# Output product in split parts, early loads, and the first self attention and experts in one phase

## The chip, the cores and the metric

The kernel runs on one core of a Trainium2 chip. The metric is device time in microseconds of one launch; the kernel before was timed three times, and one more execution of it was profiled. Times in the rows below are microseconds from the start of the profiled span.

Five engines work side by side, each with its own instruction queue, and meet at semaphores: TensorE (PE, with its weight loads as PEld), VectorE (DVE), ScalarE (ACT), GpSimd (POOL), and SyncE (SP), which here issues transfers.

## The reference, cut to what matters

Tokens `x` are 32 x 64 = 2048 rows of 256. Six residual blocks follow each other; the change touches the first three.

```
x = x + cross_attention_0(ctx_1024, ln(x))   # 16 heads of 64, softmax, out @ Wout
x = x + self_attention_0(ln(x))              # elu(q)+1, elu(k)+1, linear attention, gated
                                             # feed forward (682 wide), two layer norms
x = x + experts_0(ln(x))                     # 8 experts, gelu, top-p router with capacity
x = x + cross_attention_1(ln(x), ctx_1024)
x = x + self_attention_1(ln(x))
x = x + experts_1(ln(x))
```

The router of `experts_0`: probabilities `softmax(xn @ gate_w.T)`; for each token the experts in falling order until their sum reaches 0.9; of each expert's candidates the 256 best (the capacity) are kept. The output is the sum over the kept experts of probability times `gelu(xn @ w1.T) @ w2.T`.

## The kernel before, in words

`x_sb` holds all tokens on chip as 16 tiles of 128 rows. The phases follow one another; each is a block with its own semaphores, which are cleared between phases.

Most fp32 products are made from split parts: each operand is kept as a rounded part ("hi", fp32r) and the remainder ("lo"), and `split_matmul` (L112, records at L116, L117, L119) adds hi x hi, lo x hi and hi x lo. `remainder` (L124) makes a lo part. A product that is left in plain fp32 shows as two records.

**Cross attention** (`cross_attention_0`, tiles named x_). 128 slots of about 6.4 us in bodies of 8, four bodies to a loop. A slot handles two blocks of keys: scores (L336), softmax on ScalarE and VectorE, transposes of the weights (L324), values (L411, L414). Every second slot ends a unit (64 of them) with `add_out` (L383): it multiplies `o_T` by a slice of Wout in plain fp32, and VectorE adds the result to `x_sb` (L647). VectorE's order in a slot is written out by hand in `slot`: the remainders of e_T, maxima, normalisation, then in even slots the norm of a context tile and the remainder of qk (for the scores of the next unit), in odd slots the remainder of the turned tile, the addition, statistics, and in every fourth the remainder of the Wq slice. ScalarE makes the hi parts. SP loads slices of Wq, Wk, Wv and Wout ahead.

**Self attention** (`self_attention_0`, tiles s_). SP issues 16 transfers of weights and gains at its start; VectorE casts the hi parts of the feed-forward weights (L1055), GpSimd makes the lo parts. Then four rounds of four tiles. While round i is in the feed forward (turn_z, six gate products `gate_up(i, 0..5)`, `down`), the attention of round i + 1 (turn_x, queries_keys L1093, values L1100, weights L1110, weigh L1118) is put between the gate products. VectorE ends round i with the second layer norm (`finish`, L99, L102), GpSimd adds it to `x_sb` (`add_out`, L908). GpSimd also makes the lo parts of the gated products (`rest_of_h`), which `down` waits for, and reciprocal roots (`invert`, L108, L109).

```
for i in rounds:                       # TensorE's order
    turn_z(i); turn_x(i + 1); gate_up(i, 0); gate_up(i, 1); queries_keys(i + 1)
    gate_up(i, 2); gate_up(i, 3); values(i + 1); gate_up(i, 4); weights(i + 1)
    gate_up(i, 5); weigh(i + 1); down(i)
```

**Experts** (`experts_0`, tiles m_). First `norm_logits` for the four rounds: statistics and norm (L91) on VectorE, transposes (L1536) and logits (L1550, plain fp32) on TensorE, copies on ScalarE, lo parts on GpSimd. Then `route_0`: GpSimd's masks (`route["gpsimd"]`, L1638 to L1663), an exponential (L1667), VectorE's choice up to `q` (L1719 to L1734), the turn of q (L1672) and its spread (L1682) on TensorE, and a search in 8 digits for each expert's limit (L1746, L1747). Meanwhile TensorE does `up` and `down` products of the first four experts, whose outputs are kept unscaled (`early`). GpSimd splits the expert weights (`split_w`, four pieces an expert) and makes lo parts of the hidden tiles. Experts 4 to 7 are scaled and added when the scores are known, with the kept ones between.

Of the kernel before, what the change touches and what calls it, by code (L numbers as in the profile page):

```python
# [14 lines left out]
P = 128  # L16
# [138 lines left out]
def cross_attention_0(nc, a, k, x_sb):  # L155
# [6 lines left out]
    with ctx:  # L162
# [26 lines left out]
        u_T, o_T = sb("u_T", [P, C, 2, 2, P]), sb("o_T", [P, 2, P])  # L189
# [31 lines left out]
        e_T_mm, e_T_hi, e_T_lo, u_mm, u_sb, o_mm, o_sb, y_mm, y_added = (sem(n) for n in ("e_T_mm", "e_T_hi_sb", "e_T_lo_sb", "u_mm", "u_sb", "o_mm", "o_sb", "y_mm", "y_added"))  # L221
        dve_step, pool_step = sem("dve_step"), sem("pool_step")
# [18 lines left out]
        with nc.Block() as block:  # L241

            @block.sync
            def _(sp):
# [18 lines left out]
                def body(gg, jj):  # L263
                    tile, kk, j = 4 * (LOOP * gg + jj) + FIRST, 2 * (LOOP * gg + jj), LOOP * gg + jj
                    begins = isinstance(j, int) and j == 0
                    for half in range(2):
# [9 lines left out]
                        if not (begins and half == 0):  # L276
                            passes(y_mm, 2 * (kk + half))
                            load_w(wo, 3, 2 * jj + half, wo_loaded)
# [36 lines left out]
                sp.wait_ge(wk_loaded, 16 * (1 + loads))  # L315
                sp.wait_ge(moved, 64 * (STEPS // BODY))

            @block.tensor
            def _(pe):
# [154 lines left out]
            def _(act):  # L474
# [18 lines left out]
                def store_o(U):  # L493
                    act.wait_ge(o_mm, U + 1)
                    nc.scalar.copy(o_T[:, :, :].rearrange("p r n -> p (r n)"), o_ps).then_inc(o_sb, 1)
# [5 lines left out]
                def slot(gg, m):  # L501
# [14 lines left out]
                    else:  # L516
# [9 lines left out]
                        nc.scalar.copy(rows(0, at), hat[:, at % 2, :]).then_inc(rows_hi, 1)  # L526
                        if m % 4 == 3:
# [49 lines left out]
            def _(dve):  # L577
# [21 lines left out]

                def tile_stats(i, par):  # L600
# [11 lines left out]
                def slot(gg, m):  # L612
# [10 lines left out]
                    if m % 2 == 0:  # L623
                        tile_norm(i, at % 2)
                        rest_of_qk(BODY * LOOP // 2 * gg + m // 2 + 1)
                        if t == 0:
# [13 lines left out]
                    else:  # L640
                        dve.wait_ge(hat_hi, i + 1)
                        remainder(nc.vector, turned(1, at), tile_ps.rearrange("p (c n) -> p c n", c=C), turned(0, at)).then_inc(hat_lo, 1)
                        if not (begins and m < 3):
# [3 lines left out]
                            nc.vector.tensor_tensor(y_tile, y_tile, y_ps, ALU.add).then_inc(y_added, 1)  # L647
                        tile_stats(i + 1, (at + 1) % 2)
# [67 lines left out]
                with dve.Fori(1, STEPS // (BODY * LOOP)) as gg:  # L716
                    step.start(before + per * gg)
                    for m in range(BODY * LOOP):
                        slot(gg, m)
                dve.wait_ge(y_mm, UNITS)  # L720
# [88 lines left out]
G4 = 4  # L809
# [9 lines left out]
def self_attention_0(nc, a, k, x_sb):  # L819
# [3 lines left out]
    with ctx:  # L823
# [3 lines left out]
        def parts(name, shape):  # L827

            return sb(name + "_hi", shape, F32R), sb(name + "_lo", shape, F32R)
# [4 lines left out]
        wqkv, wg, wu = sb("wqkv", [P, C, 3 * D]), sb("wg", [P, C, FFN]), sb("wu", [P, C, FFN])  # L834
        wd = sb("wd", [P, FC, D])
        w_gu = parts("w_gu", [P, 2, C, FC * P])
        w_down = parts("w_down", [P, FC, D])
        bqk = sb("bqk", [P, 4])
        bg, bu = sb("bg", [P, FC]), sb("bu", [P, FC])
        bv, bd, g1, b1, g2, b2 = (sb(n, [P, D]) for n in ("bv", "bd", "g1", "b1", "g2", "b2"))  # L840
        same_batch = sb("same_batch", [P, P])
        xh, xT = sb("xh", [P, G4, D]), sb("xT", [P, C, N4])
        ex, pos, phi = sb("ex", [P, 4, N4]), sb("pos", [P, 4, N4]), sb("phi", [P, 4, N4])
        v = sb("v", [P, G4, D + 1])
        att = sb("att", [P, G4, P])
        den, y = sb("den", [P, G4]), sb("y", [P, G4, D])
        z, zb, zT = sb("z", [P, G4, D]), sb("zb", [P, G4, D]), parts("zT", [P, C, N4])
# [379 lines left out]

        sem.clear()

# [1633 lines left out]
```

## Time and profile before

| | |
|---|---|
| median of three runs | 1917.83 us (1914.47 to 1919.18) |
| the profiled execution, its own time | 1923.1 us |
| its span, first to last instruction | 1921.4 us |
| mean granted TensorE clock | 0.935 |
| busy in the span: PE, DVE, ACT, POOL | 1726.2, 1265.2, 844.2, 554.8 us |
| cross attention 0 | about 0 to 874 us |
| self attention 0 | about 875 to 1103 us |
| experts 0 | about 1106 to 1352 us |

The busy time of an engine is the union of its instructions; the clock is the share of full speed that TensorE was granted. The last lines are read from the names of the tiles in the trace.

### The profile page before, as it was taken

What the parts mean: (1) busy time and instruction counts of PE and PEld (TensorE: products, weight loads), DVE (VectorE), ACT (ScalarE), POOL (GpSimd) and SP (SyncE); (2) the same over time, 40 slices, a digit from 0 to 9 for tenths busy, and PEclk for the clock granted to TensorE, in tenths of its full rate; (3) what the DMA queues carried; (4) which work ended last, traced back from release to release, by engine and by line L of the source; (5) the groups of instructions that cost most, each with busy time, mean ns of one, the idle gap of its engine ahead of it and who ended that gap; (6) DMA issues with size and microseconds to landing.
All of it is one profiled execution on the core that took longest, in us unless ns stands there. A gap on an engine that the chain in (4) does not pass through costs nothing. (4 is left out here: it accounts for less than half of the span.)

```text
span 1921.4 us, 36896 instructions
## 1 busy us (share of the span) xinstructions
PE 1726.2 (90%) x12461; PEld 1493.1 (78%) x12462; DVE 1265.2 (66%) x3223; ACT 844.2 (44%) x1945; POOL 554.8 (29%) x622
## 2 busy tenths in 40 slices
PE   4999999999999999996899678899797899858997
PEld 3999999998999899994677568889553456557997
DVE  7888888887888788885466456446444488852332
ACT  3666665655566566662443134444232233312232
POOL 4111111111111111113233374465211455412332
PEclk8999999999999999997899869999899799958999
DMA  4121212211122112212000010000651400081110
GB/s 127 45 62 61 61 59 61 56 56 49 56 59 61 40 60 61 62 59 80 1 0 0 0 45 5 18 23 0 195 173 37 168 1 0 0 285 40 54 50 26
DMA packets 84561, 110.45 MB, mean 57 GB/s; under 512 B 10188, under 2 KB 62455, under 8 KB 84281
## 3 DMA queue, kind: packets, MB, share of 16 engines
q1 hardware_dynamic: 80746, 99.58, 16.6%
q0 software_dynamic: 2944, 8.13, 1.4%
q8 instruction: 87, 1.43, 0.3%
q10 hardware_dynamic: 720, 0.79, 0.1%
q14 instruction: 64, 0.52, 0.1%
HBM read 97.46 MB, written 7.21 MB: 54 GB/s over the span
## 5 line engine op out<-in xcount | busy, mean ns | idle before, releaser
L108 POOL TENSOR_SCALAR x_rstd<-x_mv 128x1 f32<-128x1 f32 (+1 forms) x71 | 19.4, 274 | 668.7 <-DVE x_mv L84 668.5
L477 ACT CAST x_e_T_hi<-x_e_T_ps 128x384 fp32r<-128x384 f32 x256 | 110.5, 483 | 230.5 <-PE x_e_T_ps L324 230.4
L124 DVE TENSOR_TENSOR x_e_T_lo<-x_e_T_ps,x_e_T_hi 128x384 fp32r<-128x384 f32 x256 | 130.8, 552 | 75.4 <-ACT x_e_T_hi L477 74.3
L485 ACT ACTIVATE x_e<-x_s_ps,x_neg_max 128x320 f32<-128x320 f32 x258 | 136.2, 528 | 92.3 <-DVE x_neg_max L586 88.2
L336 PE MATMUL x_s_ps<-x_xn_T_hi,x_qk_hi 128*128 128x320 f32 x516 | 172.6, 334 | 4.1 <-DVE x_qk_lo L124 4.1
L336 PE MATMUL x_s_ps<-x_xn_T_hi,x_qk_lo 128*128 128x320 f32 x516 | 161.4, 313 | 0.0
L336 PE MATMUL x_s_ps<-x_xn_T_lo,x_qk_hi 128*128 128x320 f32 x516 | 161.2, 312 | 0.0
L411 PE MATMUL x_u_ps<-x_e_T_hi,x_xn_hi 128*128 128x256 f32 x512 | 151.0, 317 | 0.0
L586 DVE TENSOR_REDUCE x_neg_max<-x_s_ps 128x1 f32<-128x320 f32 x258 | 125.4, 486 | 23.1 <-PE x_s_ps L336 21.8
L411 PE MATMUL x_u_ps<-x_e_T_hi,x_xn_lo 128*128 128x256 f32 x512 | 132.4, 281 | 0.0
L2650 ACT ACTIVATE m_xT<-m_bank,m_b 128x128 f32 x184 | 50.1, 384 | 148.1 <-PE m_bank L2598 148.1
L324 PE MATMUL x_e_T_ps<-ident,x_p 128*128 128x128 f32 x768 | 106.5, 275 | 8.4 <-issue 8.4
L124 POOL TENSOR_TENSOR m_h_lo<-m_h_raw,m_h_hi 128x1024 fp32r<-128x1024 f32 x32 | 81.4, 2546 | 93.8 <-ACT m_h_hi L1381 93.8
L592 DVE TENSOR_SCALAR x_p<-x_e,x_share 128x320 f32<-128x320 f32 x258 | 100.6, 390 | 9.1
L411 PEld LDWEIGHTS x_u_ps<-x_e_T_hi,x_xn_hi 128*128 128x128 f32 x512 | 96.6, 189 | 12.5 <-issue 10.8
L336 PEld LDWEIGHTS x_s_ps<-x_xn_T_hi,x_qk_hi 128*128 128x128 f32 x516 | 98.9, 192 | 4.4 <-issue 4.4
L411 PE MATMUL x_u_ps<-x_e_T_lo,x_xn_hi 128*128 128x256 f32 x512 | 102.1, 281 | 0.0
L336 PEld LDWEIGHTS x_s_ps<-x_xn_T_lo,x_qk_hi 128*128 128x128 f32 x516 | 99.3, 192 | 0.0
L336 PEld LDWEIGHTS x_s_ps<-x_xn_T_hi,x_qk_lo 128*128 128x128 f32 x516 | 98.7, 191 | 0.0
L411 PEld LDWEIGHTS x_u_ps<-x_e_T_hi,x_xn_lo 128*128 128x128 f32 x512 | 96.9, 189 | 1.6
L2214 POOL TENSOR_TENSOR s_k_diag<-s_qk_T,s_own 128x512 f32<-128x512 f32 x68 | 77.3, 1168 | 67.3 <-PE s_bank L2358 56.7
L324 PEld LDWEIGHTS x_e_T_ps<-ident,x_p 128*128 128x128 f32 x768 | 87.8, 141 | 9.4 <-issue 9.2
(446 smaller groups left out, 4948.0 us busy)
## 6 DMA issues: line engine op xcount, KB each, us to landing
m_w<-L_ffn_W SPq DMA_DIRECT2D x16, 1024.0 KB, 15.5
x_wq_raw<-w SPq DMA_DIRECT2D x34, 256.0 KB, 3.4
x_raw<-ctx SPq DMA_DIRECT2D x66, 128.0 KB, 2.1
x_wv<-w SPq DMA_DIRECT2D x32, 256.0 KB, 3.0
x_wo<-w SPq DMA_DIRECT2D x32, 256.0 KB, 2.6
x_wk<-w SPq DMA_DIRECT2D x32, 256.0 KB, 2.8
x_keys_T<-ctx_T SPq DMA_DIRECT2D x4, 2048.0 KB, 10.0
x_rows<-ctx SPq DMA_DIRECT2D x4, 2048.0 KB, 15.8
```

Source lines behind the costliest of these rows:

```text
L108: step.wait(nc.gpsimd.tensor_scalar(rstd[:, 0:n], mv[:, 0:n, 1], EPS, 1.0, ALU.add, ALU.mult))
L124: return eng.tensor_tensor(lo, x, hi.bitcast(F32), ALU.subtract)
L324: last = nc.tensor.transpose(e_T_ps[:, h, P * c:P * (c + 1)], p[:, h, P * c:P * (c + 1)], ident[:, :])
L336: last = nc.tensor.matmul(s_ps[:, h, 0:ALLK], qk[w_part][:, h, c, m % 2, :], xn_T[k_part][:, g, b, c, :], start=c == at == 0, stop=c == C ...
L411: nc.tensor.matmul(dst, xn[w_part][:, g, b, c, cols], e_T[e_part][:, c, :, :].rearrange("p h n -> p (h n)"), start=at == 0, stop=False)
L477: nc.scalar.copy(e_T[0][:, :, h, :], e_T_ps[:, h, 0:3 * P].rearrange("p (c n) -> p c n", c=3)).then_inc(e_T_hi, 1)
L485: nc.scalar.activation(e[:, h, :], s_ps[:, h, 0:ALLK], ACT.Exp, bias=neg_max[:, h:h + 1], accum_out=total[:, h:h + 1]).then_inc(exp_ready, 1)
L586: nc.vector.tensor_reduce(neg_max[:, h:h + 1], s_ps[:, h, 0:ALLK], X, ALU.max, negate=True).then_inc(max_ready, 1)
L592: nc.vector.tensor_scalar(p[:, h, 0:ALLK], e[:, h, :], share[:, h:h + 1], None, ALU.mult)
L2214: last = nc.gpsimd.tensor_tensor(k_diag[:, j % 2, b, half, :, :], keys.unsqueeze(1).to_broadcast([P, HALF, S]), own[:, :].unsqueeze(2).to_ ...
L2650: last = nc.scalar.activation(h_T[:, bass.ds(j % 2, 1), f, :].rearrange("p h n -> p (h n)"), bank[1 + f // 4][:, P * (f % 4):P * (f % 4 + ...
```

## The change

**The output product in parts.** `o_T` and the slice of Wout get hi and lo parts, and `add_out` becomes a `split_matmul`. New work: a cast of 128x512 on ScalarE and a remainder of 128x512 on VectorE in every fourth slot (`split_wo_hi` and the remainder behind the addition), a remainder of 128x256 on VectorE in every even slot (`rest_of_o`).

**The weights early.** The self attention's 16 transfers are issued on SP during the cross attention, behind the last load of x and ahead of the loop's loads; their memory is held through both phases. The weights' hi parts are now cast on ScalarE and their lo parts made on VectorE, at the start of the phase behind.

**One phase.** `self_attention_0` and `experts_0` become `attention_and_experts_0`: one block, the rounds written out, the tensors as views of shared regions. The router's norm, turn and logits for the tiles of round r are done in the body of round r + 1, those of the last round among the first expert's products. GpSimd's masks come ahead of the last round's first two remainders of h. The last round's addition goes to VectorE. ScalarE's exponential for the router comes behind four hidden tiles and their copies.

```diff
...
                 def add_out(U, half):
                     if half == 0:
-                        pe.wait_ge(wo_loaded, 16 * (U // 2 + 1))
-                    pe.wait_ge(o_sb, U + 1)
+                        pe.wait_ge(wo_lo, U // 2 + 1)
+                    pe.wait_ge(o_lo, U + 1)
                     for pair in range(2):
-                        last = nc.tensor.matmul(y_ps, o_T[:, pair, :], wo[:, pair, :], start=pair == 0, stop=pair == 1)
+                        last = split_matmul(nc, y_ps, [t[:, pair, :] for t in o_T], [t[:, pair, :] for t in wo_parts], pair == 0, pair == 1)
...
+                def rest_of_o(U):
+                    dve.wait_ge(o_sb, U + 1)
+                    remainder(nc.vector, o_T[1][:, :, :].rearrange("p r n -> p (r n)"), o_ps, o_T[0][:, :, :].rearrange("p r n -> p (r n)")).then_inc(o_lo, 1)
...
                         rest_of_qk(BODY * LOOP // 2 * gg + m // 2 + 1)
+                        if not (begins and m < 2):
+                            rest_of_o(BODY * LOOP // 2 * gg + m // 2 - 1)
...
+                        if m % 4 == 1:
+                            kk = 2 * j + t // 4
+                            dve.wait_ge(wo_hi, kk + 1)
+                            remainder(nc.vector, wo_parts[1][:, :, :], wo[:, :, :], wo_parts[0][:, :, :]).then_inc(wo_lo, 1)
...
                 load_x(4, TILES, x_rest)
+                prefetch(sp)
...
+                invert(0, 0)
                 invert(1, 0)
                 invert(0, 1)
                 shift_z(0)
+                body(0)
+                pool.wait_ge(m_w_loaded[0], 16)
+                for piece in range(W_PIECES):
+                    split_w(0, 0, piece)
+                body(1)
+                body(2)
+                last = ROUNDS - 1
+                pool.wait_ge(v_mm, 2 * ROUNDS)
+                pool.wait_ge(att_mm, ROUNDS)
+                pool.wait_ge(num_mm, G4 * ROUNDS)
+                route["gpsimd"](pool)
+                rest_of_h(last, range(2))
+                m_invert(last - 1)
+                rest_of_h(last, range(2, FC))
+                rest_of_x(last - 1)
+                pool.wait_ge(m_w_loaded[1], 16)
+                for piece in range(W_PIECES):
+                    split_w(1, 1, piece)
+                invert(2, last)
+                rest_of_hidden(0, 0)
+                rest_of_hidden(1, 1)
+                m_invert(last)
+                rest_of_hidden(2, 0)
+                rest_of_x(last)
+                rest_of_hidden(3, 1)
...
+                def m_norm(r):
+                    dve.wait_ge(m_rstd_ready, r + 1)
+                    ln_apply(nc, lambda j: y[:, j, :], lambda j: x_sb[:, G4 * r + j, :], G4, m_mv, m_rstd).then_inc(m_norm_ready, 1)
...
+                    if i:
+                        m_norm_stats(i - 1)
                     hidden(i, 2)
                     hidden(i, 3)
+                    if i:
+                        m_norm(i - 1)
                     values(i + 1)
...
+                def gates_and_more(i, more):
                     turn_z(i)
-                    turn_x(i + 1)
+                    if more:
+                        turn_x(i + 1)
                     gate_up(i, 0)
                     gate_up(i, 1)
...
                     gate_up(i, 3)
-                    values(i + 1)
+                    if more:
+                        values(i + 1)
+                        pe.wait_ge(exp_ready, 4 * (i + 2))
+                    if i:
+                        m_turn(i - 1, 2)
                     gate_up(i, 4)
-                    weights(i + 1)
+                    if i:
+                        m_logits(i - 1, 3)
...
+                up(0, 0, 0, 0)
+                up(1, 0, 1, 0)
+                up(2, 0, 2, 0)
+                pe.wait_ge(down_read, ROUNDS + 1)
+                expert_down(0, 0, 0, 0, 4)
+                pe.wait_ge(h_ready, FC * ROUNDS)
+                expert_down(1, 0, 1, 0, 6)
+                pe.wait_ge(early_kept, 1)
+                m_turn(last, 4)
+                pe.wait_ge(early_kept, 2)
+                expert_down(2, 0, 2, 0, 6)
+                m_logits(last, 4)
+                up(3, 0, 3, 0)
+                up(4, 1, 0, 0)
+                pe.wait_ge(logit_sb, ROUNDS)
+                pe.wait_ge(early_kept, 3)
+                expert_down(3, 0, 3, 0, 4)
+                up(5, 1, 1, 0)
                 route["turn_q"](pe)
                 route["spread_q"](pe)
...
+                act.wait_ge(loaded, all_loaded)
+                for raw, hi, _ in W_PARTS:
+                    nc.scalar.copy(hi, raw).then_inc(w_hi, 1)
...
+                hidden(0, 0)
+                hidden(1, 1)
+                act.wait_ge(zb_ready, ROUNDS + 1)
+                keep_early(0, 0, 4)
+                hidden(2, 0)
+                keep_early(0, 1, 6)
+                keep_x(ROUNDS - 1, 4)
+                keep_early(0, 2, 6)
+                keep_logits(ROUNDS - 1, 4)
+                hidden(3, 1)
+                hidden(4, 0)
+                keep_early(0, 3, 4)
                 route["scalar"](act)
...
```

Here `m_turn` transposes four normalised tiles (8 transposes), `keep_x` copies them out twice (`x_parts` hi and `m_xT`), `rest_of_x` makes their lo part, `m_logits` multiplies them by the gate's weights (8 products with 8 columns each), and `m_invert` is the reciprocal root of their variances.

## Rows read from the trace of the kernel before

**Rows 1.** Windows, core 0: window, length; busy PE, PEld, DVE, ACT, POOL; PEclk, DMA, GB/s.

```profile
240.00:480.00 240.00, 235.61 (x2051) 224.48 (x2050) 196.29 (x546) 143.59 (x359) 40.74 (x78) 0.99 0.19 57
...
1112.00:1140.00 28.00, 22.59 (x101) 21.62 (x102) 11.46 (x36) 10.24 (x21) 19.89 (x22) 0.50 0.07 22
```

**Rows 2.** Timeline of PE, cross attention: start, duration (us), engine, line, operation, count.

```profile
313.76 0.28 PE L414 MATMUL x_u_ps<-x_e_T_hi,x_lat_rows 128*128 128x256 f32 x1
...
314.82 0.28 PE L414 MATMUL x_u_ps<-x_e_T_lo,x_lat_rows 128*128 128x256 f32 x1
...
315.51 0.40 PE L336 MATMUL x_s_ps<-x_xn_T_hi,x_qk_hi 128*128 128x320 f32 x1
```

**Rows 3.** Timeline of DVE, the same slots.

```profile
313.82 1.22 DVE L124 TENSOR_TENSOR x_qk_lo<-x_ab_ps,x_qk_hi 128x1024 fp32r<-128x1024 f32 x1
...
321.08 0.68 DVE L124 TENSOR_TENSOR x_wq_lo<-x_wq_raw,x_wq_hi 128x512 fp32r<-128x512 f32 x1
...
321.68 1.01 DVE L124 TENSOR_TENSOR x_e_T_lo<-x_e_T_ps,x_e_T_hi 128x384 fp32r<-128x384 f32 x2
```

**Rows 4.** Timeline of SP's queue, start of the cross attention.

```profile
19.59 0.44 SPq L255 DMA_DIRECT2D x_sb<-x  x1
45.66 0.33 SPq L246 DMA_DIRECT2D x_raw<-ctx  x1
```

**Rows 5.** Timeline, start of the self attention, DVE and PE.

```profile
892.93 6.31 DVE L1055 CAST s_w_down_hi<-s_wd 128x1280 fp32r<-128x1280 f32 x2
...
894.23 3.62 PE L1100 MATMUL s_bank<-s_wqkv,s_xT 128*128 128x256 f32 x16
...
901.71 3.79 PE L1110 MATMUL s_bank<-s_phi 128*128 128x128 f32 x16 [3.87 <-DVE s_phi L966]
```

**Rows 6.** Timeline, second round of the self attention, DVE, POOL, PE.

```profile
974.07 3.80 DVE L99 SCALAR_TENSOR_TENSOR s_out<-s_out,s_mv,s_g 128x256 f32<-128x256 f32 x4 [1.62 <-POOL s_rstd L109]
...
974.01 2.40 POOL L903 TENSOR_TENSOR s_zb<-s_z,s_bd 128x1024 f32<-128x1024 f32 x1
...
979.91 2.36 POOL L908 TENSOR_TENSOR x_sb<-x_sb,s_out 128x1024 f32 x1 [3.50 <-DVE s_out L102]
...
985.30 2.54 POOL L124 TENSOR_TENSOR s_h_lo<-s_hT,s_h_hi 128x512 fp32r<-128x512 f32 x2 [3.04 <-ACT s_h_hi L1202]
...
988.87 3.62 PE L1100 MATMUL s_bank<-s_wqkv,s_xT 128*128 128x256 f32 x16
```

**Rows 7.** Lines, router: operation, tile, count, busy, mean ns, idle before, releaser.

```profile
L1550 PE MATMUL m_bank<-m_nl_w,m_xT 128*128 128x8 f32 x64 | 13.7, 354 | 0.0
...
L1536 PE MATMUL m_bank<-ident,m_xh 128*128 128x128 f32 x32 | 7.8, 426 | 21.3 <-DVE m_xh L91 21.3
```

**Rows 8.** Timeline, last round, POOL and PE; the masks stand in the router.

```profile
1069.68 2.37 POOL L908 TENSOR_TENSOR x_sb<-x_sb,s_out 128x1024 f32<-128x1024 f32 x1 [3.25 <-DVE s_out L102]
...
1135.60 0.15 POOL L1638 MEMSET m_lower<- 128x64 f32 x1
...
1142.11 0.14 POOL L1663 IOTA m_cand_i<- 128x1 int32 x1
...
1077.35 0.39 PE L119 MATMUL s_bank<-s_zT_hi,s_w_gu_lo 128*128 128x512 f32 x1
```

**Rows 9.** Timeline, last layer norm and the router's choice, DVE and ACT.

```profile
1095.79 0.69 DVE L1011 TENSOR_TENSOR s_out<-s_bank,s_zb 128x512 f32<-128x512 f32 x1 [4.28 <-PE s_bank L119]
...
1099.87 1.67 DVE L99 SCALAR_TENSOR_TENSOR s_out<-s_out,s_mv,s_g 128x256 f32<-128x256 f32 x4 [1.53 <-POOL s_rstd L109]
...
1144.48 0.31 ACT L1667 ACTIVATE m_p<-m_p 128x128 f32<-128x128 f32 x1 [5.18 <-DVE m_p L1580]
...
1148.14 5.56 DVE L1719 TENSOR_TENSOR m_csum<-m_csum,m_order 128x16 f32<-128x16 f32 x6
...
1165.62 0.29 DVE L1734 TENSOR_TENSOR m_q<-m_q,m_keep 128x128 f32<-128x128 f32 x1
...
1176.08 1.16 DVE L1746 TENSOR_TENSOR m_trial<-m_prefix,m_cand_bits 128x1 int32<-128x1 int32 x1 [0.22 <-DVE m_rows L1741]
```

More of the change, by code:

```diff
@@ L2 @@
+import math
 from contextlib import ExitStack
@@ L944, in _ @@
+                rest_of_hidden(0, 0)
[4 more added lines that the diff above has]
+                rest_of_hidden(3, 1)
+                with pool.Fori(0, E0 // 2 - 1) as ep:
+                    for par in range(2):
+                        expert(2 * ep + 1 + par, par)
+                expert(E0 - 1, None)
             @block.vector
@@ L1064, in _ @@
                 rest_of_z(0)
-                head, per = step.n, 4 + 1 + 1 + 2
-                with dve.Fori(0, ROUNDS - 2) as i:
-                    step.start(head + per * i)
-                    body(i, True)
-                    assert step.n == per
-                step.start(head + per * (ROUNDS - 2))
-                body(ROUNDS - 2, False)
-                for f in range(FC):
-                    hidden(ROUNDS - 1, f)
-                finish(ROUNDS - 1, turn=False)
+                for i in range(ROUNDS - 1):
+                    body(i, i + 2 < ROUNDS)
@@ new lines, in _ @@
+                last = ROUNDS - 1
+                hidden(last, 0)
+                hidden(last, 1)
+                m_norm_stats(last - 1)
+                hidden(last, 2)
+                hidden(last, 3)
+                m_norm(last - 1)
+                hidden(last, 4)
+                hidden(last, 5)
+                dve.wait_ge(m_turned, last)
+                finish(last, turn=False)
+                dve.wait_ge(out_ready, last + 1)
+                nc.vector.tensor_tensor(x_sb[:, G4 * last:TILES, :], x_sb[:, G4 * last:TILES, :], out[:, :, :], ALU.add).then_inc(x_added, 1)
@@ L1146, in down, with m_turn, m_logits @@
                             last.then_inc(down_mm, 1)
-                def body(i):
+                def m_turn(r, first):
+                    pe.wait_ge(m_norm_ready, r + 1)
+                    turn(y, first, m_turned)
+                def m_logits(r, at):
+                    pe.wait_ge(gate_loaded, 16)
+                    pe.wait_ge(m_turned_sb, r + 1)
+                    for j in range(G4):
+                        for c in range(C):
+                            last = nc.tensor.matmul(bank[at][:, E0 * j:E0 * (j + 1)], m_xT[:, c, P * j:P * (j + 1)], gate_w[:, c, :],
+                                                    start=c == 0, stop=c == C - 1)
+                    last.then_inc(logit_mm, 1)
@@ L1163, in _, with early_expert @@
+                def early_expert(e, between=lambda r, half: None):
+                    for r in range(ROUNDS):
+                        n = ROUNDS * e + r
+                        up_ahead(n, e % 2, r, e // 2)
+                        between(r, 0)
+                        pe.wait_ge(early_kept, n)
+                        expert_down(n, e % 2, r, e // 2, 4)
+                        between(r, 1)
                 turn_x(0)
-                pe.wait_ge(qkv_loaded, 16 * 2)
+                pe.wait_ge(loaded, all_loaded)
@@ L1379, in hidden, with keep_early @@
                     last.then_inc(h_stored, 1)
                     act.wait_ge(h_stored, n + 1)
-                    nc.scalar.copy(h[0][:, par, :, :], h_raw[:, par, :, :]).then_inc(h_hi, 1)
-                norm["scalar"](act)
+                    nc.scalar.copy(m_h[0][:, par, :, :], m_h_raw[:, par, :, :]).then_inc(m_h_hi, 1)
+                def keep_early(e, r, first):
+                    for half in range(2):
+                        act.wait_ge(m_down_mm, 2 * (ROUNDS * e + r) + half + 1)
+                        dst = early_y[:, bass.ds(e, 1), G4 * r + 2 * half:G4 * r + 2 * half + 2, :].rearrange("p e t d -> p (e t d)")
+                        last = nc.scalar.copy(dst, bank[first + half][:, :])
+                    last.then_inc(early_kept, 1)
```

596 lines of the change are left out of this document (305 added, 291 removed).

## The prediction, made before the change was run

> **What bounds the kernel now.** I read the table of windows first. In the first cross attention TensorE is busy for 235.6 of 240 us at clock 0.99, and VectorE for 196.3; where the router makes its logits, TensorE is busy most of the time but at clock 0.50 [rows 1]. So the first 874 us are TensorE's, with VectorE 18% below it; behind them, what counts is where TensorE waits and at which clock it comes back. The timelines of single engines then give the prices. I do the sum against the profiled execution's own 1923.1 us (span 1921.4) and carry the difference over to the median of the runs, 1917.83, which lies 5.3 us lower. A difference within 0.3%, 5.8 us, can't be told from none.
>
> **Cross attention, output product in parts.** An fp32 product of 256 columns costs two records; sixteen of them took 3.62 us, and without the last one's drain that is 0.216 us each [rows 6]. Ten split products from 313.76 to 314.82 us stand 0.118 us apart [rows 2]. Four records (0.86 us) become six (0.71), so TensorE saves 0.16 us in each of 64 units, 10 us in all. On the other side VectorE gets a remainder of 128x256 in every second slot, and a remainder of 128x512 in every fourth. The latter is priced like the one from 321.08 to the next instruction at 321.68, 0.60 us [rows 3]; the former, of half the columns, at 0.33 by an estimate from it, with a tenth of it fixed. With some 0.15 of waiting for ScalarE's cast that is 4 x 0.33 + 2 x 0.75 = 2.8 us per eight slots. Is that hidden? The remainder of qk ends at 313.82 + 1.22 = 315.04 [rows 3], and the scores that need it start at 315.51 [rows 2]: 0.47 us of slack. VectorE goes straight on from 321.08 into the e_T remainder at 321.68 with no gap, so it is the late engine there, and what is added in one slot arrives at the next qk. Replaying eight slots, VectorE comes 0.48 us late to the first even slot and 0.81 to the second; TensorE waits some 0.2 and 0.55 us, and the rest is absorbed where VectorE waits for e_T anyway. So 0.74 us of new waits stand against 0.64 saved: 16 periods give +1.6, and one exposed remainder at the end 0.4. I take +2. The lower bound is all of it hidden, -10; above, half of VectorE's 2.8 us reaching TensorE: 16 x (1.4 - 0.64) = +12.
>
> **Prefetch.** The 16 transfers are issued on SP's queue ahead of the loop's first loads. That queue has nothing to issue from 20.03 to 45.66 us [rows 4], and at its rate of some 0.45 us for one transfer sixteen take about 7; they land under 850 us of cross attention, and nothing waits for them there. I cost them at nothing. Without that cover the loop's first loads would come some 7 us later, once. In front of the first attention weights stand today the two casts of the down weight, 6.31 us on VectorE, and the weights start only at 901.71 us, though TensorE's products before them end at 894.23 + 3.62 = 897.85 [rows 5]. With casts on ScalarE and remainders on VectorE before the first products are done, they start there: 3.9 us. TensorE has also gone cold in this wait: the sixteen weights take 3.79 us [rows 5], which at the higher of the two clocks is half, and the product after them is as long at the lower clock: 3.7 us for both. I take -7; -4 if the engine is still cold, -8 at best.
>
> **Router's tiles in the rounds.** At half clock the turns cost 7.8 us and the logits 13.7 for four rounds [rows 7], so at full clock 1.0 + 1.7 = 2.7 us a round, all of it TensorE's. What ends last before the turn? GpSimd: add_out until 979.91 + 2.36 = 982.3, the first expert's weight pieces (two remainders of 1.27 and two casts of about half, some 4.2 with gaps) until 986.5, two remainders of h, 2.54, the reciprocal root, about 1.5, to 990.5 [rows 6]; then VectorE's norm, about 1.7, or 2.9 if the next remainder holds it: 992.2 to 993.4. TensorE ends values at 988.87 + 3.26 = 992.1 [rows 6]. So 0 to 1.3 us of stall; I take 1.0 in both middle rounds, since without the weight pieces VectorE's own gate products come before the norm: 2 x 3.7 = +7.4 (5.4 to 9). ScalarE's four copies out of the turn, about 0.5 us each, and its copy of the logits run under the fifth gate product; what they hold back is the next gate's activation, which has a product's time to spare. If that cover is gone, they cost up to 2 us a round.
>
> **Last round.** The masks are moved from the router to this point of GpSimd's queue: they take 1135.60 to 1142.25, 6.65 us [rows 8]. Queued behind them: the remainders of h, the root, and behind it on VectorE the norm, for which TensorE's turn waits. add_out ends at 1069.68 + 2.37 = 1072.05 [rows 8], the remainder of x (1024 columns, priced as 2.54 [rows 6]) at 1074.6, masks 1081.2, h 1083.7, root 1085.2, norm 1086.9 to 1088.1. TensorE ends its third and fourth gate products at 1077.6 [rows 8] and, in order, can't go to the fifth. It idles 9.9 us, then runs the turn and the fifth product cold, some 2 us more, and 2.7 of new work: +15 (9 if the masks go faster without what they share with today, 17 at most).
>
> **From the end of the last down product to the digit search.** Let E be that end (1095.8 before). Today the digits start at 1176.08, E + 80.3 [rows 9]. By then TensorE has done six up and four down products of the first experts, and the new order puts the same ten ahead of q's turn, so the time of the digits' start can be compared as it stands. Twelve records of 512 columns or 24 of 256 come to 2.8 us a product [rows 2]. New chain: layer norm applied from E + 4.1 as now (1099.87), twice 1.67 us [rows 9] if alone. But GpSimd's remainders of the first two hidden tiles, 2.5 us each, now run beside it; the same operation took 3.80 us where GpSimd's addition of 2.40 us had begun just ahead of it, against 1.67 alone [rows 6, 9]. The two remainders fall between E + 5 and E + 10.3, so the layer norm ends at E + 12.3 in place of 7.4. Then the addition (1.3, estimated from the 1.67 of four such pieces), the statistics (1.8, what lies between 1095.79 and 1099.87 without the addition ahead and the wait) and the root (1.5): 16.9. The norm is held by the third remainder: 20.8. TensorE has done three ups and two downs by 13.9, idles until 20.8, comes back at the lower clock, turns (2.0), does the third down (4.6) and the logits (1.6): 29. Two ups end at 34.5, the wait for the fourth hidden tile's remainder at 36.2, its down at 38.9; ScalarE's copies, queued ahead of the exponential, at 39.7, the exponential with its table at 41.3. From the exponential's end to q it takes 21.1 us now (1144.79 to 1165.91), of which GpSimd's pieces hold some 8.9: six additions of sixteen columns take 5.56 us, and three more groups look like that [rows 9]. GpSimd will be doing less then; I take 12.2 + 3.7: q at 57.2. TensorE has been idle for 16 us, so turn and spread are cold: 6.4, digits at E + 63.6. Saved: 16.7 us; 24 if GpSimd holds nothing back, 11.5 if it holds q's chain for 8.9 again. After that the two kernels have equal work.
>
> **The rest.** The views in other buffers move no work. The unrolled rounds make the code longer, which no row of before prices; TensorE's stalls for the next instruction are nowhere a releaser in the rows I have, so I put it at nothing and leave it to the range.
>
> **Sum.** 2 - 7 + 7.4 + 15 - 16.7 = +0.7 us, 1924 for the profiled execution and 1919 for the median.
>
> **Rivals.**
> VectorE has room in the cross attention (faster): the 18% of the window speak for it, the slack of 0.47 us against. The ten us are kept: -10 + 0.4 in place of +2, in all -11: 1907.
> GpSimd holds nothing in the tail (faster): -7.4 more, 1911. For it speaks that one of the two may come just ahead of the other; against it the 3.80 us.
> VectorE sets the cross attention's pace (slower): +12 in place of +2, 1929. Its place is the scores' wait for the qk remainder; it decides once such waits exceed the 0.64 us per eight slots that the product saves by more than 5.8 / 16 = 0.36.
> GpSimd holds q's chain as long as now (slower by a little): 5.2 us lost, 1924. The Trainium skill's "SBUF — State Buffer" (section Who interferes with whom) says that a VectorE instruction with two SBUF inputs and a GpSimd instruction that reads SBUF exclude each other for the whole instruction; by that rule, each remainder met costs up to its whole length. The trace agrees: 3.80 us beside an addition of 2.40, against 1.67 alone.
> The prefetch doesn't do what it says (slower): the start waits for something else than landing, such as VectorE's queue; the 7 us are lost, 1926.
>
> **How the numbers follow.** Forecast, the terms cancel: 0.33. VectorE has room 0.20; tail free 0.14; VectorE sets the pace 0.14; q held 0.12, half of it within the bound; no gain at the start 0.07. Faster: 0.34, slower 0.14 + 0.07 + 0.06 = 0.27, the same 0.39. The likeliest case alone spans 1913 to 1925. To leave out no more than 2 in 10 the range goes to 1900, which takes in most of the first rival, and 1932.
>
> **What would show it.** TensorE waiting for the qk remainder in even slots (0.7 us per eight) and 874 us for this phase within 2; attention weights near 898 us of the old clock; a gap of ten us ahead of the turn in the last round, with GpSimd in its masks; a layer norm of 3.8 us beside the hidden remainders; digits 64 us after the last down product. The prediction is wrong if the cross attention shortens by more than 5 us, if that gap is missing, or if the tail saves 25.

## The result, and the profile after

The changed kernel takes 1905.37 us (median of five runs, 1904.78 to 1907.7); the kernel before 1917.83 in the same comparison. The ratio is 0.9943 with a 95% interval of 0.9928 to 0.9957: some 11 to 12 us faster (8 to 14 by the interval), where I had forecast no change that can be measured.

The profiled execution's own time was 1905.2, at its median; that of the kernel before lay 5.3 us above its median. The difference sits in the later phases, which are the same code: from the first product of the second cross attention to the end they take 559.9 us in the one trace and 554.4 in the other. So I compare the traces up to that first product, which starts at 1361.5 us before, in the first line below, and at 1348.74 after, in the second (columns of the first: count, duration in ns, first and last start):

```profile
L1970 PE MATMUL x_bank<-x_wk,x_wq x8: 634/634/774, 1361.5 to 1366.3; 128*128 128x256 f32 x8
```

```profile
1348.74 2.05 PE L2103 MATMUL x_bank<-x_wk,x_wq 128*128 128x256 f32 x4 [8.31 <-DMA x_bo<-L_xattn_bo]
```

That is 12.7 us, and it agrees with the medians. Rows below without another word are of the timeline, as in [rows 2]. By my own terms, each read between the same two instructions in both traces:

| stage | from, to | before | after | measured | forecast |
|---|---|---|---|---|---|
| cross attention | start, last addition to x | 873.85 | 864.99 | -8.9 | +2 |
| start of the self attention | then the first gate product | 50.2 | 42.9 | -7.3 | -7 |
| rounds 1 to 3 | then the third round's second layer norm | 140.1 | 146.7 | +6.6 | +7.4 |
| last round | then the last round's second layer norm | 35.8 | 50.8 | +15.0 | +15 |
| to the digits | then the start of the digits, as in [rows 9] | 76.2 | 58.1 | -18.1 | -16.7 |
| behind it | then the next phase's first product | 185.4 | 185.3 | -0.1 | 0 |

Five of six terms came out within 1.4 us. The sixth, the cross attention, is off by 11 us, most of the error.

The window of the changed kernel that answers to the first of [rows 1]: VectorE has gone from 196.3 to 209.6 of 240 us busy, TensorE is as full as it was.

```profile
240.00:480.00 240.00, 236.97 (x2136) 225.88 (x2136) 209.60 (x583) 146.96 (x374) 42.30 (x81) 1.00 0.19 57
```

The start, for [rows 5]: weights at 889.21, right behind the values (885.75 to 889.37), and now 1.95 us in place of 3.79.

```profile
889.21 1.95 PE L1319 MATMUL s_bank<-s_view 128*128 128x128 f32 x16
```

The last round, for [rows 8]: the masks run from 1064.82 to 1071.51, the norm waits 7.23 us for GpSimd's root, the turn 11.11 us for the norm (forecast 9.9).

```profile
1064.82 0.18 POOL L1771 MEMSET s_w<- 128x64 f32 x1
...
1075.40 2.32 DVE L92 TENSOR_SCALAR s_y<-x_sb,s_m_mv,s_m_rstd 128x256 f32<-128x256 f32 x4 [7.23 <-POOL s_m_rstd L110]
...
1077.77 1.97 PE L1291 MATMUL s_bank<-ident,s_y 128*128 128x128 f32 x8 [11.11 <-DVE s_y L92]
```

The tail, for [rows 9]: both passes of the layer norm are stretched by GpSimd's remainders, to 3.87 and 3.70 us, as the row of 3.80 in [rows 6] had suggested; the exponential ends at 1140.42 (E + 39.2 with E = 1101.3), q is turned at 1155.09 after 14.12 us of idle time, and the digits start at 1163.47 (E + 62.2; forecast 63.6). The exponential's wait is worth a second look: its logits were there at 1128.3.

```profile
1105.34 3.87 DVE L100 SCALAR_TENSOR_TENSOR s_y<-s_y,s_mv,s_g 128x256 f32<-128x256 f32 x4 [1.53 <-POOL s_rstd L110]
1109.24 3.70 DVE L103 SCALAR_TENSOR_TENSOR s_y<-s_y,s_rstd,s_b 128x256 f32<-128x256 f32 x4
...
1140.11 0.31 ACT L1800 ACTIVATE s_w<-s_w 128x128 f32<-128x128 f32 x1
...
1155.09 0.45 PE L1805 MATMUL s_bank<-ident,s_w 128*128 128x128 f32 x1 [14.12 <-DVE s_w L1867]
```

**Where the cross attention's 8.9 us came from.** The start of the qk remainder marks each unit of two slots. From one to the fourth next I get the period of eight slots:

| units | where in the loops | before | after |
|---|---|---|---|
| 4 to 16 (3 periods) | first pass, written out | 51.21 each | 50.53 each |
| 16 to 20 | into the second pass | 51.32 | 51.70 |
| 20 to 32 | second pass | 51.21 | 51.20 |
| 32 to 36 | return of the loop | 57.44 | 53.51 |
| 36 to 48 | third pass | 51.20 | 51.20 |
| 48 to 52 | return of the loop | 57.15 | 54.00 |
| 52 to 64 | last pass | 51.21 | 51.20 |

So there are three different things. In the first pass the product's saving is kept whole: 0.68 us a period, 2.0 in all. In the other passes it is lost whole. The rows of the changed kernel show there one idle time of 0.28 us a period ahead of the scores; by the starts of the scores, set against the first pass, they come 0.09 and 0.53 us later at two places of each period, where I had forecast waits of 0.2 and 0.55. And 7.1 us come from the two returns, of which I had said nothing. TensorE's waits of the whole kernel before (us in total, times, longest) and its two returns:

```profile
PE x_e_T_ps L324 <- issue: 8.4, 4, 2.9
```

```profile
450.41 0.33 PE L324 MATMUL x_e_T_ps<-ident,x_p 128*128 128x128 f32 x1 [1.78 <-issue]
453.35 0.90 PE L324 MATMUL x_e_T_ps<-ident,x_p 128*128 128x128 f32 x3 [2.62 <-issue]
...
660.80 0.32 PE L324 MATMUL x_e_T_ps<-ident,x_p 128*128 128x128 f32 x1 [1.12 <-issue]
...
664.01 0.77 PE L324 MATMUL x_e_T_ps<-ident,x_p 128*128 128x128 f32 x5 [2.88 <-issue]
```

```profile
PE x_s_ps L339 <- DVE x_qk_lo L125: 8.4, 16, 2.5
...
PE x_e_T_ps L327 <- issue: 2.6, 2, 1.3
```

```profile
196.03 0.48 DVE L103 SCALAR_TENSOR_TENSOR x_hat<-x_hat,x_rstd,x_bm 128x256 f32<-128x256 f32 x1
...
400.45 0.48 DVE L103 SCALAR_TENSOR_TENSOR x_hat<-x_hat,x_rstd,x_bm 128x256 f32<-128x256 f32 x1 [0.15 <-DVE x_hat L100]
```

Theory: the returns' stalls depend on where the loop's code lies, and any edit that moves it would have won most of the 7 us; the product's worth is 10 us, which the loops' waits on VectorE eat up. Rivals: the transfers issued early relieve the returns; VectorE is simply full.

### The profile page after: what moved, and what is told of

Same layout as the page of the kernel before. It is cut to its first block and busy times, and to the rows that moved or that the text cites. A ratio compares the mean times of both kernels' runs of the same rounds, so it can differ in the third digit from the quotient of the medians.

```text
span 1903.1 us, 37142 instructions
## 1 busy us (share of the span) xinstructions
PE 1702.7 (89%) x12589; PEld 1473.7 (77%) x12590; DVE 1303.7 (69%) x3320; ACT 848.8 (45%) x1977; POOL 545.0 (29%) x617
## 5 line engine op out<-in xcount | busy, mean ns | idle before, releaser
L117 PE MATMUL s_bank<-s_view,s_view 128*128 128x256 f32 (+1 forms) x584 | 202.1, 346 | 12.3 <-DVE s_view L125 5.7
L120 PE MATMUL s_bank<-s_view,s_view 128*128 128x256 f32 (+1 forms) x584 | 194.4, 333 | 1.3 <-POOL s_view L125 1.3
L118 PE MATMUL s_bank<-s_view,s_view 128*128 128x256 f32 (+1 forms) x584 | 195.1, 334 | 0.0
L125 POOL TENSOR_TENSOR s_view<-s_view,s_view 128x512 fp32r<-128x512 f32 (+2 forms) x76 | 142.3, 1884 | 179.4 <-ACT s_view L1566 108.8
L414 PE MATMUL x_u_ps<-x_e_T_hi,x_xn_hi 128*128 128x256 f32 x512 | 139.4, 294 | 0.0
L117 PEld LDWEIGHTS s_bank<-s_view,s_view 128*128 128x128 f32 x584 | 114.2, 196 | 30.2 <-DVE s_view L125 6.4
L598 DVE TENSOR_REDUCE x_neg_max<-x_s_ps 128x1 f32<-128x320 f32 x258 | 120.8, 484 | 14.8 <-PE x_s_ps L339 13.3
L120 PEld LDWEIGHTS s_bank<-s_view,s_view 128*128 128x128 f32 x584 | 113.9, 195 | 12.4 <-POOL s_view L125 1.5
L118 PEld LDWEIGHTS s_bank<-s_view,s_view 128*128 128x128 f32 x584 | 113.9, 195 | 10.5 <-issue 0.7
L604 DVE TENSOR_SCALAR x_p<-x_e,x_share 128x320 f32<-128x320 f32 x258 | 104.7, 406 | 9.1
```

The source lines that it names most:

```text
L117: nc.tensor.matmul(out, lhs[0], rhs[0], start=start, stop=False)
L118: nc.tensor.matmul(out, lhs[0], rhs[1], start=False, stop=False)
L120: return nc.tensor.matmul(out, lhs[1], rhs[0], start=False, stop=stop)
L125: return eng.tensor_tensor(lo, x, hi.bitcast(F32), ALU.subtract)
L414: nc.tensor.matmul(dst, xn[w_part][:, g, b, c, cols], e_T[e_part][:, c, :, :].rearrange("p h n -> p (h n)"), start=at == 0, stop=False)
L598: nc.vector.tensor_reduce(neg_max[:, h:h + 1], s_ps[:, h, 0:ALLK], X, ALU.max, negate=True).then_inc(max_ready, 1)
```

## The experiments

Each was timed in five rounds beside the kernel before, whose median was 1915.9 to 1917.6 us there. The changed kernel was not timed again with them, so a difference from its 1905.37 us is one between medians of different rounds; I take it as uncertain by some 2 us, by how far the median of the kernel before moved. Periods and stages are read from one trace of each kernel.

**1. The cross attention of the changed kernel alone,** in the kernel before, without early loads and fused phases.

```
-        cross_attention_0(nc, a, k, x_sb)
+        cross_attention_0(nc, a, k, x_sb, lambda sp: None)   # the changed kernel's function
```

> The kernel before with the cross attention of the changed kernel: the output product in parts and its remainders, without the early loads and without the fused phases. Theory 'place of the code': the 8.9 us that the cross attention gained come from its own code (first pass of 32 slots without loop registers, and shorter stalls for instructions at the two returns of TensorE's loop), so its last addition ends near 865 us instead of 873.9 and the kernel takes about 1909 (8 to 9 us less than before). Rival 'early loads': the returns got shorter because transfers moved; then only the first pass's 1.9 us are kept, the last addition ends near 872 and the time is about 1916.

Measured: 1904.10 us, ratio 0.993 (0.9914 to 0.9946). The last addition stands at 864.40, the periods are those of the changed kernel to 0.4 us. The early loads have no part in it. Of the 13.5 us that this kernel gains by the medians, 9.4 lie in the cross attention; in the trace another 2.4 lie at the start of the self attention and 2.7 behind the digits, where nothing was edited. So this is at least as fast as the whole change: the early loads, the fused phase and the moved masks together are worth nothing that can be measured, as the sum of their terms had it (-1.3 us).

**2. Eight passed waits.** The kernel before with nothing but these lines ahead of TensorE's first pass:

```
-                pe.wait_ge(lat_ready, 2)
+                for _ in range(9):
+                    pe.wait_ge(lat_ready, 2)
```

> The kernel before, its computation untouched, with eight further waits of TensorE on a semaphore that is long passed, ahead of the first pass. Theory 'place of the code': today TensorE stalls twice at each return of its loop (1.8 + 2.6 and 1.1 + 2.9 us), the second time a few instructions behind the loop's head; with the head moved by eight instructions only one of the two is left, the periods that hold a return shorten from 57.4 to 54 us, and the kernel takes about 1911 (6 to 7 us less). Rival 'product': the returns shorten only where the product or VectorE's order changes; then nothing moves, 1917.8.

Measured: 1907.70 us, ratio 0.9945 (0.9929 to 0.9962): as much as the whole change, though not all of it by the returns. One stall is left at each return, and the periods with a return are 53.47 and 53.18 us:

```profile
450.72 0.87 PE L324 MATMUL x_e_T_ps<-ident,x_p 128*128 128x128 f32 x6 [1.51 <-issue]
```

The cross attention gained 7.3 us. In the trace another 2.3 lie at the start of the self attention, where the product behind the weights took 2.0 us in place of 3.8, at the higher clock; no edit of mine aimed at it.

**3. Sixty-four of them** (`range(65)` in the same place).

> The kernel before with 64 further passed waits of TensorE ahead of the first pass, in place of the eight tried already. Theory 'place of the code': with the loop's head far from where the second stall struck, each return has one stall of 1 to 2 us, as with eight: the periods that hold a return are 53.2 to 54 us, the time about 1907. Rival 'any shift, by chance': the stall depends on the moment rather than on the place; then the periods lie anywhere between 51 and 57.5.

Measured: 1911.71 us, ratio 0.9973 (0.9961 to 0.9986). The periods with a return are 53.34 and 53.49, one stall each, as forecast. The median is 4 us above that of eight waits: the first four units came 2.6 us later, the start did not get the higher clock (49.7 us against 47.8). A second place confirms the first, and none of the other traces has the second stall either, at whatever moment its returns come.

The traces' records of transfers say more about the second stall. They list 16 KB transfers of kind "instruction" (queue q8; in the kernel before 15 of them from 240 to 440 us). In every kernel that keeps TensorE's loop one of them begins 0.5 to 0.6 us after TensorE comes back from the first stall of a return (1.1 us once). Only in the kernel before does TensorE stand still then: the transfers begin at 450.88 and 661.36 us, inside its second stalls (450.73 to 453.35 and 661.13 to 664.01), and take 0.96 and 1.29 us. So the second stall goes with a fetch of code that in the shifted copies passes unnoticed. That TensorE waits for this fetch is inferred, and why the wait outlasts the transfer by 1.4 to 1.5 us is not shown.

**4. VectorE's slots written out,** in the changed kernel.

```
-                    begins = isinstance(gg, int)
+                    begins = isinstance(gg, int) and gg == 0
...
-                with dve.Fori(1, STEPS // (BODY * LOOP)) as gg:
+                for gg in range(1, STEPS // (BODY * LOOP)):
```

> The changed kernel with VectorE's 128 slots of the cross attention written out, so that its waits compare with constants; all other engines keep their loops. Theory 'loop overhead': behind the first pass VectorE spends 0.15 us more at each step that waits for its own last result, which delays the qk remainder by what the product saved; written out, the period of eight slots goes from 51.2 to 50.5 us in the later passes, and the kernel takes about 1897 (8 us less than the changed kernel's 1905). Rival 'VectorE is full': the remainders themselves set the pace whatever the waits; the period stays 51.2 and the time 1905.

Measured: 1898.18 us, ratio 0.9898 (0.9878 to 0.9918). The later periods are 50.53 us, as in the first pass, but for the two at TensorE's returns, 52.26 and 52.22 (53.51 and 54.00 before this edit). The step ahead of the qk remainder no longer waits, and the e_T remainder even has to wait for ScalarE: VectorE isn't full. Writing the slots out also takes VectorE's own return and its register addresses away; what its waits alone are worth was not tried apart.

```profile
336.12 0.48 DVE L103 SCALAR_TENSOR_TENSOR x_hat<-x_hat,x_rstd,x_bm 128x256 f32<-128x256 f32 x1
336.53 1.22 DVE L125 TENSOR_TENSOR x_qk_lo<-x_ab_ps,x_qk_hi 128x1024 fp32r<-128x1024 f32 x1
...
338.60 1.02 DVE L125 TENSOR_TENSOR x_e_T_lo<-x_e_T_ps,x_e_T_hi 128x384 fp32r<-128x384 f32 x2 [0.52 <-ACT x_e_T_hi L480]
```

The cross attention ends 9.6 us earlier; 7.2 are left at the end, since the last round took 54.4 in place of 50.8 us, the same instructions at a mean granted clock of 0.78 in place of 0.85.

**5. TensorE's slots written out,** in the changed kernel (the same edit on TensorE).

> The changed kernel with TensorE's 128 slots of the cross attention written out; all other engines keep their loops. Theory 'place of the code': the stall at a return comes with the jump; without a jump the two periods that hold one go from 53.5 and 54.0 us to 51.2 to 51.5, TensorE has no wait for instructions left there, and the kernel takes about 1901 (4 to 5 us less than the changed kernel's 1905), while the other periods stay 51.2. Rival 'the loops of the other engines': their jumps hold the same two periods; nothing moves, 1905.

Measured: 1907.38 us, ratio 0.9955 (0.9942 to 0.9967). A miss: the periods with a return are 54.03 and 55.17, no shorter. TensorE's stalls are gone, but VectorE's loop has its own return (idle for 3.00 us at the first and 2.60 at the second), and TensorE waits for that now:

```profile
450.79 1.02 DVE L125 TENSOR_TENSOR x_e_T_lo<-x_e_T_ps,x_e_T_hi 128x384 fp32r<-128x384 f32 x2 [3.00 <-issue]
```

```profile
456.61 0.39 PE L339 MATMUL x_s_ps<-x_xn_T_hi,x_qk_hi 128*128 128x320 f32 x1 [1.71 <-DVE x_qk_lo L125]
```

**6. Both written out in the kernel before,** nothing of the change in it.

> The kernel before, nothing of the change in it, with VectorE's and TensorE's slots of the cross attention written out. Theory: the two returns cost 6.2 and 5.9 us and the product's saving of 0.64 to 0.68 us in eight slots is TensorE's own; so here all periods are 51.2 us (TensorE's work with the whole product), the cross attention ends near 861.7 us (12.1 less than before, 10 more than the 851.6 of the written-out kernel with the product in parts), and the kernel takes about 1904. Rival 'VectorE's waits also hold the kernel before': then its periods shorten below 51.2 as well, and the written-out product would be worth less than 10 us.

Measured: 1902.28 us, ratio 0.9929 (0.9915 to 0.9944). Every period, the returns too, is 51.20 to 51.22, and the cross attention ends at 862.61. In experiment 9, with the product in parts and both engines written out, every period from unit 20 on is 50.5 and the end is 851.58 and 852.30 in its two kernels. So the product in parts is worth 10 to 11 us where nothing else is in its way. With the loops it is worth 2: the cross attention ends at 866.51 in experiment 2 and at 864.40 in experiment 1, each with one stall at a return.

**7. The early loads undone,** in the changed kernel: the 16 transfers at the start of the fused phase again.

> The changed kernel with the self attention's 16 transfers issued at the start of the fused phase again, as before the change; casts stay on ScalarE, remainders on VectorE. My step 'prefetch': the early transfers save 7 us at the start (TensorE gets its weights for the first product and is not held by the casts); issued late, the first gate product comes 50 us after the cross attention's end again instead of 43, and the kernel takes about 1912 (7 us more than the changed kernel's 1905). Rival 'casts alone': only the casts under GpSimd's remainders held the start; then it is 44 to 46 us and 1907.

Measured: 1915.89 us, ratio 1.0002 (0.9993 to 1.0011), 10.5 us more than the changed kernel, where I had expected 7. The start takes 52.5 us in place of 42.9: TensorE waits 12.37 us ahead of its first product, as ScalarE, whose casts now wait for the loads, copies the turned tiles late.

```profile
886.51 8.56 PE L1302 MATMUL s_bank<-s_view,s_w 128*128 128x512 f32 x16 [12.37 <-ACT s_view L1497]
```

**8. The masks behind the norm's root, and the exponential ahead of the hidden tiles,** each alone in the changed kernel.

```
-                route["gpsimd"](pool)
                 rest_of_h(last, range(2))
                 m_invert(last - 1)
+                route["gpsimd"](pool)
```

> The changed kernel with GpSimd's masks put behind the first two remainders of h and the reciprocal root of the last round, instead of ahead of them. My step 'last round': the masks' 6.65 us hold the norm for which TensorE's turn waits (11.1 us of idle time in this trace); moved, the turn waits some 2 to 3 us only, and the last down product ends 8 us earlier, about 1897 in all (7 to 9 us less than the changed kernel). Rival 'other work comes last': the remainder of x and the layer norm's end hold the turn nearly as long; gain 2 us or less, 1903.

Measured: 1899.90 us, ratio 0.9909 (0.9891 to 0.9927), 5.5 less. The turn's wait fell from 11.11 to 5.54 us and not to 2 or 3: the remainder of x still stands ahead, and the norm, 1.38 us alone (experiment 9), now runs beside the masks' first instructions and took 3.33.

```
                 keep_logits(ROUNDS - 1, 4)
+                route["scalar"](act)
                 hidden(3, 1)
                 hidden(4, 0)
                 keep_early(0, 3, 4)
-                route["scalar"](act)
```

> The changed kernel with the router's exponential moved in ScalarE's order, from behind the fourth and fifth hidden tile and their copies to right behind the copy of the last logits. In the trace VectorE waits 10.5 us for it there and TensorE then 14.1 us for q. Theory 'the order on ScalarE is the tail's bound': the digit search starts 7 to 8 us earlier and the kernel takes about 1897.5. Rival 'TensorE's products are the bound': the two hidden tiles come 3 us later with two more table loads ahead of them, the products before q's turn end as late, and at most 2 us are won: 1903.

Measured: 1900.16 us, ratio 0.992 (0.9907 to 0.9932), 5.2 less. From the layer norm to the digits 51.0 us in place of 58.1, as forecast; TensorE's wait for q is 6.6 in place of 14.1. Two microseconds of it are missing at the end, as the last round once more ran at the lower mean clock (54.2 us at 0.79).

**9. Together:** both engines written out, masks and one remainder of x behind the norm (with a wait for it), exponential early; and then two more waits on GpSimd.

> The changed kernel with four edits: VectorE's and TensorE's slots of the cross attention written out; GpSimd's masks and one remainder of x behind the last round's norm; the router's exponential right behind the logits. If the terms add up: 9.6 us (VectorE's waits) + 4.5 (returns) + 8 (masks, with the norm no longer held by them) + 7.5 (exponential) less than 1905, about 1876. Rival 'one bound behind another': without returns and with shorter slots ScalarE or the qk remainder bounds the slots, and the two gains of the tail overlap: 1885 or more.

Measured: 1877.60 us, ratio 0.98 (0.9787 to 0.9813). No period from unit 4 on is above 50.8, the cross attention ends at 851.58; the turn's wait is 2.85 us. The total is the one expected (1876), its parts less so: 13.4 us in the cross attention (expected 14.1) and 7.3 from the layer norm to the digits (7.5), but only 3.5 in the last round (8), which ran at a mean clock of 0.82; some 2 us come from stretches at which no edit aimed.

```
                 invert(2, last)
+                pool.wait_ge(out_ready, last + 1)
                 rest_of_hidden(0, 0)
                 rest_of_hidden(1, 1)
                 m_invert(last)
+                pool.wait_ge(m_norm_ready, last + 1)
                 rest_of_hidden(2, 0)
```

> The kernel that came out at 1877.6 us with two further waits on GpSimd: the first two hidden remainders only when the last layer norm has been applied, the third only when the router's norm is done. In the traces GpSimd's remainders stretch these operations of VectorE from 1.67 to 3.7 and 3.9 us and from 1.4 to 3.4. Theory 'GpSimd holds the chain': the turn of the last tiles comes about 4 us earlier, the digits too, 1873.5. Rival 'TensorE's products come last': the first two down products wait 2 to 3 us more for the remainders and the turn stands behind them; 1877 or more.

Measured: 1874.28 us, ratio 0.9787 (0.9769 to 0.9805). With GpSimd held back, the two passes and the norm take what they take alone:

```profile
1083.48 1.67 DVE L100 SCALAR_TENSOR_TENSOR s_y<-s_y,s_mv,s_g 128x256 f32<-128x256 f32 x4 [1.54 <-POOL s_rstd L110]
1085.19 1.67 DVE L103 SCALAR_TENSOR_TENSOR s_y<-s_y,s_rstd,s_b 128x256 f32<-128x256 f32 x4
...
1094.10 1.38 DVE L92 TENSOR_SCALAR s_y<-x_sb,s_m_mv,s_m_rstd 128x256 f32<-128x256 f32 x4 [4.12 <-POOL s_m_rstd L110]
```

Layer norm to digits is 48.9 us in place of 50.9: 2 of the 4 us; the first two down products wait 2.19 and 1.05 us for their remainders, as the rival had it. That the time still came out near 1873.5 is in part luck: the last round took 41.5 us in place of 47.3 (mean clock 0.93 against 0.82), although the new waits stand behind it, and the phases behind the experts took 4.8 us longer in this trace. The rule that I cited from the Trainium skill, "SBUF — State Buffer", section Who interferes with whom, agrees with what the two passes show: 1.67 us each with GpSimd held back, against 3.84 and 3.69 in the kernel without the two waits.

## Why the prediction was wrong

The step that failed is the first term of the sum, "I take +2" for the cross attention; measured, -8.9: -7.1 at the two returns of the loop, -2.0 in the first pass, near nothing elsewhere. Three parts of that step:

- **"16 periods give +1.6".** I replayed one period of a loop's pass and multiplied. In the passes with loops the replay was nearly right: 0.74 us of new waits against 0.64 saved, +0.10 a period, where the trace shows 0.00. But four of the 16 periods are written out, their waits are constants, and there VectorE is early enough: 0.68 us kept in each of the three behind the start. "VectorE goes straight on [...] so it is the late engine there" was true of the slots that I had looked at, all from the second pass.
- **The returns of the loop had no term.** 6.2 and 5.9 us went there in the kernel before, of which 8.4 in TensorE's waits for "issue". They got shorter by 3.9 and 3.2 us; eight passed waits ahead of the loop, without the product, made both 4.0 shorter. The term is an accident of where the loop's code lies and not a gain of the change.
- **"TensorE's stalls for the next instruction are nowhere a releaser in the rows I have"** was wrong: the profile's page has them in the group of the transposes of the softmax. I had looked at windows that hold no return.

The first rival, "VectorE has room in the cross attention", gave 1907 and so almost the time, but for a cause that the runs deny: the returns gave 7.1 of the 8.9 us, and outside the first pass VectorE had no room until its loop was written out. That 1907 is near 1905 is luck.

The other terms stood. The prefetch saved 7.3 us at the start, by the steps that I gave for it (no cast on VectorE ahead of the weights, the higher clock); undone alone it costs 9.6 us. About 1.8 of the 7.3 is the clock of the product behind the weights, which came back by itself in three of four copies that kept the old start (2.0 us in experiments 1, 2 and 6, 3.8 in experiment 3 and in the kernel before). The middle rounds cost 6.6, the last 15.0, the latter by the wait that I had placed: masks, remainders, root, norm, turn. The time from E to the digits fell by 18.1 against 16.7; of the 3.7 us for which I let GpSimd hold q's chain, the trace shows some 2.5. The bound of the exponential by the order on ScalarE I had counted without seeing that it was a choice; it was worth 7.

What remains open: whether it is the fetch of code that TensorE waits for at a return, and what decides at which clock TensorE runs the last round. With the same instructions it took 50.8 us at 0.85 in the changed kernel and 54.2 to 54.4 at 0.78 to 0.79 in three copies; in the two kernels of experiment 9 it took 47.3 at 0.82 and 41.5 at 0.93, and there, behind the same wait of 2.85 us, the turn ran 1.97 us in the one and 1.09 in the other.

## What to carry to other kernels

Before costing an edit inside a loop, read one period at the loop's return and one in each written-out pass, not only one in the middle: the period with a return told of 6 us that no edit was aimed at. When a kernel with long loops gets faster or slower, try the same kernel with a few idle instructions ahead of the loop first: here eight of them won as much as the whole change, 7.3 us of it in the cross attention. A saving on the bound engine counts only as far as the next engine's lateness allows: writing out that engine's loop brought back the saving that its waits had hidden, 0.67 us a period, and 3.0 us in the two periods with a return.

## What the runs showed of the hardware that was not expected

- A return to the head of a long loop cost TensorE 1.1 to 2.9 us for each stall, two of them in the kernel before and one in every copy whose code was shifted; VectorE had 3.0 and 2.6 us at its own (experiment 5).
- A wait against a register with a second instruction behind it left VectorE idle for 0.15 us at each dependent step; against a constant it was 0.04.
- The same instructions in the last round took 50.8 or 54.4 us, at a mean granted clock of 0.85 or 0.78, and 47.3 or 41.5, at 0.82 or 0.93, without any edit near them.
